# An AdaLN attention and mixture-of-experts layer: wider weighted sums shared with GpSimd, equal groups, and another order at the end

## The edit

The weighted sums go over 512 columns (both halves of the queries) in one matmul. In 15 of a block's 32 tiles GpSimd multiplies a quarter of the queries by the reciprocal sums and adds them up in `pool_sum`, and TensorE leaves them out; once a block TensorE adds `pool_sum` to `R` with four matmuls. The groups become eight of four blocks (184 jobs). The last group's jobs all lie behind the last scores, in three sets of buffers that lie in the ring `E`, with their first and second layers interleaved. The last four blocks are gathered and normalised in buffers of their own, two pieces of work by VectorE and GpSimd that were a loop over one buffer; the blocks of the group before are gathered behind the last scores as well.

```diff
+QUARTER = POS // 4
+SHARED = [tile % 2 == 1 and tile < TILES - 1 for tile in range(TILES)]
+SHARES = sum(SHARED)
...
-GROUP_SIZES = (4, 4, 4, 4, 4, 4, 3, 2, 1, 1, 1)
+GROUP_SIZES = (4,) * 8
...
+TAIL_SETS = 3
...
-    for g in range(NG):
+    for g in range(NG - 1):
...
+    jobs = range(FIRST_JOB[NG - 1], FIRST_JOB[NG])
+    assert tile <= NT
+    tile = NT + TABLE_READY + 2
+    order = [("xT", jobs[0]), ("xT", jobs[1]), ("U", jobs[0])]
+    for j in jobs:
+        order += [("U", j + 1)] * (j + 1 in jobs) + [("xT", j + 2)] * (j + 2 in jobs) + [("Y", j)]
+    for kind, n in order:
+        at[kind, n] = tile
+        tile += 1
...
+def job_set(j):
+    return (0, j) if j < TAIL_JOB else (1 + (j - TAIL_JOB) % TAIL_SETS, (j - TAIL_JOB) // TAIL_SETS)
+def job_before(j):
+    n = j - 1 if j < TAIL_JOB else j - TAIL_SETS
+    return n if n >= 0 and job_set(n)[0] == job_set(j)[0] else None
+def stores_to(j):
+    return [sum(job_set(n)[0] == k for n in range(j + 1)) for k in range(1 + TAIL_SETS)]
...
-    for b in range(BLOCKS):
-        done = JOB_AT["Y", FIRST_JOB[GROUP_OF[b] + 1] - 1] + 3
-        free = max(done, free)
+    for b in range(FIRST_BLOCK[NG - 1]):
+        g = GROUP_OF[b]
+        free = max(free, JOB_AT["Y", FIRST_JOB[g + 1] - 1] + 3, NT + TABLE_READY + 3 if g == NG - 2 else 0)
...
+def shares_to(T):
+    b, tile = divmod(T, TILES)
+    return SHARES * b + sum(SHARED[:tile + 1])
...
-        w1s = sb("w1s", [P, 2, FF])
-        w2s = sb("w2s", [P, NF, D])
-        bias_s = [sb(f"bias_s{n}", [P, NF + D]) for n in range(2)]
-        xs = sb("xs", [P, D])
-        xT = sb("xT", [P, 2, P])
-        hid = sb("hid", [P, NF, P])
-        ysb = sb("ysb", [P, D])
+        def tail_part(n, first, shape):
+            return E[n][:, first:first + shape[0] * shape[1]].rearrange("p (a b) -> p a b", a=shape[0])
+        w1s = [sb("w1s", [P, 2, FF])[:, :, :]] + [tail_part(n, 0, (2, FF)) for n in range(TAIL_SETS)]
+        w2s = [sb("w2s", [P, NF, D])[:, :, :]] + [tail_part(n, 1024, (NF, D)) for n in range(TAIL_SETS)]
+        xs = [sb("xs", [P, D])[:, :]] + [E[n][:, 2048:2048 + D] for n in range(TAIL_SETS)]
+        xT = [sb("xT", [P, 2, P])[:, :, :]] + [tail_part(n, 2304, (2, P)) for n in range(TAIL_SETS)]
+        hid = [sb("hid", [P, NF, P])[:, :, :]] + [tail_part(n, 2560, (NF, P)) for n in range(TAIL_SETS)]
+        ysb = [sb("ysb", [P, D])[:, :]] + [E[n][:, 3072:3072 + D] for n in range(TAIL_SETS)]
+        bias_s = [sb(f"bias_s{n}", [P, NF + D])[:, :] for n in range(2)] + [E[n][:, 3328:3328 + NF + D] for n in range(TAIL_SETS)]
...
+        last_parts = [[tail_part(RING - 2 + n // 2, 2048 * (n % 2) + 512 * k, (2, D)) for k in range(4)] for n in range(GROUP_SIZES[NG - 1])]
...
+                if j == TAIL_JOB:
+                    sp.wait_ge(r_tile_done, NT)
+                row = row_reg[j] = sp.value_load(job_entry(j, 1), min_val=0, max_val=BUFS * BUF_ROWS - P)
+                e = expert_reg[j] = sp.value_load(job_entry(j, 0), min_val=0, max_val=NE - 1)
+                if prev is not None:
+                    wait_piece(sp, "xT", prev)
+                sp.dma_start(xs[k], sorted_dram[bass.ds(row, P), :]).then_inc(xs_in[k], 16)
+                if prev is not None:
+                    wait_piece(sp, "U", prev)
+                sp.dma_start(w1s[k], W1[bass.ds(e, 1), :, :].rearrange("e (k p) f -> p (e k) f", p=P)).then_inc(w1_in[k], 16)
...
-            def weighted(T, unit):
+            def weighted(T, e):
                 b, tile = divmod(T, TILES)
-                if unit == 0:
+                if e == 0:
                     pe.wait_ge(wsum_ready, T + 1)
-                h, e = unit // 2, unit % 2
+                heads = E[T % RING][:, :].rearrange("p (h q e r) -> p q e h r", h=2, q=4, e=2)
+                h = slice(1, 2) if e == 0 and SHARED[tile] else slice(0, 2)
                 for q in range(4):
-                    a0 = ((4 * h + q) * 2 + e) * ROWS
-                    last = pe.matmul(R[32 * q:32 * q + 32, h, :], wsum[T % 3][:, DH * (1 - e):DH * (3 - e)], E[T % RING][:, a0:a0 + ROWS],
-                                     start=(tile == 0 and unit == 0), stop=(tile == TILES - 1 and unit == 3), skip_group_check=True)
-                if unit == 3:
+                    last = pe.matmul(R[32 * q:32 * q + 32, h, :], wsum[T % 3][:, DH * (1 - e):DH * (3 - e)], heads[:, q, e, h, :],
+                                     start=(tile == 0 and e == 0), stop=(tile == TILES - 1 and e == 1), skip_group_check=True)
+                if e == 1:
                     last.then_inc(r_tile_done, 1)
+            def add_pool_sum(b):
+                pe.wait_ge(pool_added, SHARES * (b + 1))
+                for q in range(4):
+                    last = pe.matmul(R[32 * q:32 * q + 32, 0, :], ones_col[:, :], pool_sum[:, q * ROWS:(q + 1) * ROWS],
+                                     start=False, stop=True, skip_group_check=True)
+                last.then_inc(r_block_done, 1)
...
-                            for unit in range(4):
-                                weighted(T - 4, unit)
+                            weighted(T - 4, 0)
+                            weighted(T - 4, 1)
                         elif ch == 2:
                             weighted(T - 3, 0)
+                        elif ch == 3:
                             weighted(T - 3, 1)
-                        elif ch == 3:
-                            weighted(T - 3, 2)
-                            weighted(T - 3, 3)
+                    if tile == 2 and ch == 3 and 1 <= b <= BLOCKS:
+                        add_pool_sum(b - 1)
...
+                    if SHARED[(T - RING) % TILES]:
+                        dve.wait_ge(pool_added, shares_to(T - RING))
...
-                dve.wait_ge(r_tile_done, TILES * (b + 1))
+                dve.wait_ge(r_block_done, b + 1)
...
+            for n in range(GROUP_SIZES[NG - 1]):
+                mix_last(n)
+                if n > 0:
+                    normalise_last(n - 1)
+            normalise_last(GROUP_SIZES[NG - 1] - 1)
...
+            def add_tile(T):
+                part = E[T % RING][:, 0:2 * QUARTER].rearrange("p (c g e r) -> p c g e r", c=2, g=2, e=2)[:, :, :, 0, :]
+                sums = pool_sum[:, :].rearrange("p (c g r) -> p c g r", c=2, g=2)
+                b, tile = divmod(T, TILES)
+                n = shares_to(T)
+                if n > 1:
+                    pool.wait_ge(pool_added, n - 1)
+                if not any(SHARED[:tile]):
+                    if due(b):
+                        pool.wait_ge(r_block_done, b)
+                    pool.tensor_scalar(sums, part, rz[T % 3][:, :], 1.0, ALU.mult, ALU.mult).then_inc(pool_added, 1)
+                else:
+                    pool.tensor_scalar(part, part, rz[T % 3][:, :], 1.0, ALU.mult, ALU.mult).then_inc(pool_scaled, 1)
+                    pool.wait_ge(pool_scaled, n - 1 - b)
+                    pool.tensor_tensor(sums, sums, part, ALU.add).then_inc(pool_added, 1)
...
+            def gather_last(n):
+                b = FIRST_BLOCK[NG - 1] + n
+                if n == 0:
+                    for k, count in enumerate(stores_to(NJ - 1)):
+                        pool.wait_ge(y_stored[k], 16 * count)
+                for k in range(2):
+                    for t in range(2):
+                        pool.indirect_dma_start(last_parts[n][k][:, t, :], None, sorted_dram,
+                                                bass.IndirectOffsetOnAxis(ap=row_of[:, b, t, k:k + 1], axis=0)).then_inc(last_gathered[n], 16)
...
+                    if SHARED[(T - 2) % TILES]:
+                        add_tile(T - 2)
...
+            gather_last(0)
+            for n in range(1, GROUP_SIZES[NG - 1]):
+                gather_last(n)
+                deviation_last(n - 1)
+            deviation_last(GROUP_SIZES[NG - 1] - 1)
```

More of the change, by code:

```diff
@@ L200, in adaln_layer @@
               for n in ("one", "two", "out")}
+        last_st, last_mv, last_ve, last_rs, last_nm = (
+            [sb(f"last_{n}{k}", [P, 2, w] if w else [P, 2]) for k in range(GROUP_SIZES[NG - 1])]
+            for n, w in (("st", 6), ("mv", 2), ("ve", 0), ("rs", 0), ("nm", 0)))
         mhalf = sb("mhalf", [P, 2])
@@ L262, in adaln_layer @@
         x_in, x1_in = sem("x_in"), sem("x1_in")
-        xs_in, w1_in, w2_in, bias_in, y_stored = sem("xs_in"), sem("w1_in"), sem("w2_in"), [sem("bias_in0"), sem("bias_in1")], sem("y_stored")
+        xs_in, w1_in, w2_in, y_stored = ([sem(f"{n}{k}") for k in range(1 + TAIL_SETS)] for n in ("xs_in", "w1_in", "w2_in", "y_stored"))
+        bias_in = [sem(f"bias_in{k}") for k in range(2 + TAIL_SETS)]
+        last_kept_in = [sem(f"last_kept_in{n}") for n in range(GROUP_SIZES[NG - 1])]
+        last_gathered = [sem(f"last_gathered{n}") for n in range(GROUP_SIZES[NG - 1])]
+        last_link, last_mixed, last_centred, last_normed = sem("last_link"), sem("last_mixed"), sem("last_centred"), sem("last_normed")
```

(94 more changed lines are left out.)

61 lines of the change are left out of this document (41 added, 20 removed).

## The program it belongs to

```python
Q = (X @ Wq + bq).reshape(N, 16, L, 16) / 16      # K alike; V without the scale
scores = einsum('neax,nebx->neab', Q, K)
A = softmax(scores, axis=2)                       # normalised along a
Out = einsum('neab,neax->neax', A, V)             # the sum of A over b, times V
attn = Out.reshape(N, L, 256) @ Wo + bo
# feed-forward half: 8 experts, the best 2 for each row
logits = h @ Wg + bg
w = softmax(top 2 logits)
y = sum over the 2 of w * (relu(h @ W1[e] + b1[e]) @ W2[e] + b2[e]) + h
f = gamma * layernorm(y) + beta
```

## Where the time went without the edit

| What | Value |
|---|---|
| Time, median of 3 (lowest to highest) | 5929.33 us (5926.92 to 5934.4) |
| Profiled execution: its time, its span | 5924.37 us, 5922.4 us |
| Busy: PE, DVE, ACT, POOL | 5316.7 (90%), 5088.9 (86%), 4317.6 (73%), 2003.2 us (34%) |
| 4400 to 5500 us: PE, DVE busy; granted clock | 1051.80, 1002.47 us; 0.98 |
| 5500 to 5650 us: PE, DVE busy; granted clock | 114.50, 60.74 us; 0.84 |
| 5750 us to the end (173 us): PE, DVE busy; granted clock | 79.85, 7.84 us; 0.75 |
| Second-layer matmul instructions from 5700 us on | 152, 8 a job |
| Chain that ended last | PE 58%, DVE 19%, issue 10%, DMA 7%, SPq 5% |

### Its profile

One profiled execution on the slowest core, in us unless ns is written; L12 is line 12 of the kernel. 1 busy time (PEld: TensorE's weight loads), 2 busy tenths in 40 slices (PEclk: granted clock), 3 DMA queues, 4 the chain that ended last, 5 costly groups with the idle time before them and its releaser, 6 DMA issues.

```text
span 5922.4 us, 126567 instructions
## 1 busy us (share of the span) xinstructions
PE 5316.7 (90%) x48170; PEld 2560.7 (43%) x48170; DVE 5088.9 (86%) x10213; ACT 4317.6 (73%) x3491; POOL 2003.2 (34%) x3972
## 2 busy tenths in 40 slices
PE   3899999998999989998999999999899999999854
PEld 1333334453344434543344434444345444445543
DVE  3999998898988899989988999888999899999500
ACT  2888887787877777877877778777778777778511
POOL 1232332234522244223532345223543234434411
PEclk7999999999999999999999999999999999999877
DMA  4343224432444424243343413444243344443444
GB/s 114 85 109 70 31 44 90 93 90 55 81 105 93 85 52 97 87 90 71 76 96 87 98 53 73 109 89 90 49 94 90 86 105 108 100 104 105 138 147 130
DMA packets 526544, 528.53 MB, mean 89 GB/s; under 512 B 39792, under 2 KB 431728, under 8 KB 525936
## 3 DMA queue, kind: packets, MB, share of 16 engines
q1 hardware_dynamic: 513648, 486.87, 36.3%
q0 software_dynamic: 12288, 33.57, 1.7%
HBM read 390.65 MB, written 129.65 MB: 88 GB/s over the span
## 4 chain that ended last, share of the span: by engine, by line
PE 58%; DVE 19%; issue 10%; DMA 7%; SPq 5%; POOL 0%; ACT 0%; POOLq 0%; DVEq 0%; ACTq 0%
PE R L591 22%; PE S L580 20%; DVE E L715 17%; DMA xs<-sorted_dram 5%; PE M L554 5%; PE M L544 4%; PE M L505 3%; SPq L370 3%; DMA k_dram<-kparts 1%; PE S L554 1%; PE M L490 1%; PE M L514 1%; SPq L420 0%; SPq L419 0%; SPq L426 0%
## 5 line engine op out<-in xcount | busy, mean ns | idle before, releaser
L715 DVE TENSOR_SCALAR_CACHE_REDUCE E<-S 128x1024 f32<-128x1024 f32 x4096 | 4846.3, 1218 | 444.6 <-PE S L580 414.2
L640 ACT ACTIVATE E<-E,row_min 128x4096 f32<-128x4096 f32 x1024 | 3803.0, 3715 | 598.6 <-DVE row_min L722 598.2
L580 PE MATMUL S<-qT,kT 128*128 128x512 bf16 x8192 | 2398.3, 385 | 218.8 <-DVE E L715 175.4
L591 PE MATMUL R<-E,wsum 128*32 128x256 f32 x32768 | 2211.1, 389 | 0.0
L897 POOL TENSOR_TENSOR rz<-zsum,minus_one 128x1 f32<-128x1 f32 x1024 | 564.4, 551 | 3206.9 <-ACT E L640 3205.0
L591 PEld LDWEIGHTS R<-E,wsum 128*32 128x32 f32 x32768 | 864.6, 110 | 1233.0 <-issue 771.5
L580 PEld LDWEIGHTS S<-qT,kT 128*128 128x128 bf16 x8192 | 592.0, 98 | 1474.9 <-DVE E L715 723.9
L658 ACT ACTIVATE hid<-M,bias_s 128x128 f32<-128x128 f32 x724 | 206.3, 368 | 359.4 <-PE M L544 359.4
L544 PEld LDWEIGHTS M<-xT,w1s 128*128 128x128 f32 x2896 | 381.4, 193 | 51.2 <-issue 0.7
L554 PE MATMUL M<-w2s,hid 128*128 128x256 f32 x1448 | 380.4, 387 | 4.1 <-DMA w2s<-in_L_ffn_W 4.1
L544 PE MATMUL M<-xT,w1s 128*128 128x128 f32 x2896 | 382.5, 276 | 0.0
(11 more groups left out here) (179 smaller groups left out, 2599.9 us busy)
## 6 DMA issues: line engine op xcount, KB each, us to landing
w1s<-in_L_ffn_W SPq DMA_DIRECT2D x205, 512.0 KB, 3.9
w2s<-in_L_ffn_W SPq DMA_DIRECT2D x205, 512.0 KB
sorted_dram<-hid SPq DMA_DIRECT2D x12, 2816.0 KB, 18.3
qT<-q_dram SPq DMA_DIRECT2D x256, 128.0 KB, 9.4
kT<-k_dram SPq DMA_DIRECT2D x256, 128.0 KB, 10.2
bias_s<-bias_dram SPq DMA_DIRECT2D x205, 130.0 KB, 2.7
xs<-sorted_dram SPq DMA_DIRECT2D x205, 128.0 KB, 3.2
sorted_dram<-ysb SPq DMA_DIRECT2D x205, 128.0 KB
```

Source lines behind the costliest of these rows:

```text
L580: last = pe.matmul(S[n % 3][:, h, :], kT[b % 2][:, tile_cols(tile)], qT[b % 2][:, q0:q0 + 512], start=True, stop=True)
L591: last = pe.matmul(R[32 * q:32 * q + 32, h, :], wsum[T % 3][:, DH * (1 - e):DH * (3 - e)], E[T % RING][:, a0:a0 + ROWS], start=(tile == 0 ...
L640: nc.scalar.activation(E[T % RING][:, :], E[T % RING][:, :], ACT.Exp, bias=row_min[T % 3][:, :], scale=-1.0, accum_out=zsum[T % 3][:, :]). ...
L715: dve.tensor_scalar(E[T % RING][:, ch * CHUNK:(ch + 1) * CHUNK].rearrange("p (h n) -> p h n", h=2), S[n % 3][:, :, :], -1.0, None, ALU.mul ...
```

## Timing with the edit

The kernel now needs 2.6% less time.

The changed kernel takes 5775.68 us (median of 4, 5767.09 to 5778.13) against 5928.98 us; the ratio is 0.9737 with a 95% interval of 0.9721 to 0.9754. It is 2.6% faster, and less so than the range forecast.

The account below looks back on a forecast made before the run. TensorE was taken to bound heavy tiles, VectorE the rest. About 235 us back, less 1 us x 32 and 50 us of stalls, made 150 us net; the tail gave 120 to 150 us: 5640 us, range 5540 to 5770.

Parts of the forecast that it names:

- The tail: After the last scores: about 360 us becomes 240 us (60 ahead, 23 jobs at 6.5, 30 behind), 120 to 150 us less.
- the three sets: Job buffers in the tail: with loads no longer in the way, about 6.5 us a job instead of some 10 us.
- The wide sums: TensorE's weighted sums in the main phase: half the instructions, same columns, 0.12 us off a burst, 108 of 235 us.
- The columns left out: TensorE in shared tiles of the main phase: half of one burst goes, about 0.4 us a tile, some 94 us.
- the block's extra sum: Main phase, once a block: adding GpSimd's sums costs about 1 us x 32.
- The stalls by GpSimd: Main phase, 480 shared tiles: 3.6 us of GpSimd work each, ahead of what other engines await; 50 us charged.
- The sharing as a whole: Main phase: columns left out, less the block's extra sum and GpSimd's stalls, 94 - 32 - 50 = 12 us.
- Fewer jobs in the main phase: Heavy tiles there fall from about 500 to 450; 50 x 0.65 us gained, 33 us.
- two limits: Main phase: TensorE bounds tiles with a heavy side piece (5.66 us), VectorE the others near 5.0 us.

## Looking back

### Why the prediction was wrong

The direction and the total of the tail (the stretch behind the last scores) were right; the size in the main phase ahead of it was not. The forecast was 5640 us (5540 to 5770); measured were 5776 us.

**The main cause of the measured outcome** is the new end with the equal groups. After the last scores the kernel takes 244.9 us instead of 370.7 us, 125.8 of the 148.4 us that the profiled executions differ by. By the traces, 23 expert jobs lie there instead of 33, and ten jobs at the old 10.4 us each are 104 us; each job left takes 5.9 us instead of 10.4, worth another 104 us; the wait for the first job costs 73 us and what follows the last one 10 us more. With equal groups, the new end and wide sums, but nothing shared with GpSimd, the kernel took 5786 us: 144 of the 153 us, without GpSimd's help. No run took the groups and the new end apart, nor the three buffer sets from the order of the layers.

**The tail: right in the total, partly by luck in its terms.** 120 to 150 us were forecast, 125.8 measured. The after side was summed from 60 us ahead of the jobs, 23 jobs at 6.5 us (150 us) and 30 us behind. Measured were 73, 136 and 37 us, so the misses cancelled. The forecast also gave the three sets the credit for taking loads out of the way, and the chain does not bear that out. Before, a job's `xs` was free 7 us before its next load was issued; the load stood in SyncE's queue behind the store of the last result, and it still stands behind a store in the changed kernel. In two jobs compared, 11.1 and 6.8 us long, 1.9 of the 4.3 us saved are TensorE's matmuls at the full clock.

**The wide sums: the failed step.** The prediction took 0.12 us off each burst, since the matmuls are halved, which is 108 of its 235 us in the main phase. With the wide sums alone the kernel took 5929.8 us against 5930.2 (ratio 1.0004, 0.9994 to 1.0013). A burst fills the same 1.00 us with 8 instructions of 611 ns as with 16 of 389 ns. The rows of before showed bursts at one width only; nothing in them said that instructions, and not columns, cost the time. The Trainium skill, TensorEngine Tiling (Array Packing), section Instruction Overhead, states about 60 cycles of overhead for each matmul. Read as time added to each, this would have made halving their number pay; the run with wide sums alone shows no such gain.

**The columns left out: right in kind, and worth more than forecast.** Where GpSimd takes a quarter, TensorE's burst lasts 0.57 instead of 1.00 us. The forecast counted 0.42 us in about 225 tiles with a heavy side piece, some 94 us, and took 32 us off for the block's extra sum. With GpSimd's part left out and the columns still spared, the kernel took 5693 us against 5786: 93 us, the extra sum included (that sum was busy for 19.7 us in all, not 32). The columns spared are some 206 us of TensorE's time in 480 tiles, so only about half of it shortened the kernel. When TensorE also left out one full burst in each of those tiles (480 us by the burst's length, 339 us less busy), only 66 us more came back, and VectorE was busy for 4981 of 5271 us. The granted clock fell to 0.95 in that run, and no run parts its share.

**The stalls by GpSimd: right in kind, too small.** 50 us were charged. Leaving its work on the 480 tiles out (1.12 us of scaling and 2.39 us of adding, 3.5 us together, near the 3.6 us forecast) saved 83 us; doing it for nothing beside an unrelieved TensorE cost 60 us. (The forecast's 0.3 us for scaling 256 columns does not stand in its row, which shows 476 ns; one instruction over 1024 columns took 1118 ns.) The trace shows one way: GpSimd works through its queue in order, so the 0.55 us reciprocal that the next weights need stood behind 3.5 us of scaling and adding and 2.2 us of splits, and TensorE began its burst 1.67 us late. TensorE's waits for `wsum` were 85.2 us in the changed kernel and 60.6 us with the unused work, close to the two costs. But moving the shared tiles from odd to even places cut this wait to 65.9 us and ScalarE's wait for the split of k from 63.6 to 1.5 us, and the time stayed at 5780 us. So that GpSimd's work costs 83 us is shown; through which waits it does is not.

**The sharing as a whole: right by luck.** The forecast's terms give 94 - 32 - 50 = 12 us; measured were 93 - 83 = 10 us, with both sides some 30 us larger than forecast.

**Fewer jobs in the main phase: half the forecast.** The forecast took heavy pieces from about 500 to 450, and 50 times 0.65 us made 33 us. The last scores came 16 us earlier with nothing shared. The trace of before has 172 jobs in the main phase, two heavy pieces each, and 128 other heavy pieces: 472, not 500. So 22 went, and 22 times 0.65 us is 14 us.

The sum in the prediction's own terms: wide sums 108 forecast and 0 measured; columns and block sum 62 and 93; jobs 33 and 16; stalls -50 and -83. That is 153 us forecast and 26 us found, against 23 us in the traces. That the main phase has two limits (TensorE in the heavy tiles, VectorE in the rest) fits the runs, but the floor lay higher than forecast: even the kernel with the most sums left out needed 5271 us for 1024 tiles, 5.15 us a tile, where the forecast had 5.0 us. One cost is not in the forecast at all: in the changed kernel TensorE stopped 21 times for one late load, 187.8 us together. That can account for nearly half of VectorE's 405 us of idle time there; no run took it away.

The Trainium skill, SBUF — State Buffer, section Who interferes with whom, says that a VectorE instruction with at most one SBUF input, outside the two-port modes, does not contend with GpSimd. The trace agrees: VectorE's copy of a chunk, which reads PSUM, took 1218 ns with GpSimd 34% busy and 1218 ns with it 61% busy. So GpSimd's cost does not come from a slower copy.

### What to carry to other kernels

Before crediting a change that halves the instructions and keeps the columns, ask whether the burst's length follows the instructions or the columns; if the rows show one width only, give it a chance and not a sum. Moving work from the limiting engine to an idle one is worth at most the room up to the next engine's busy time, and here less: 10 us of some 400. Count against it the delay of the small instructions that stand behind the moved work in an in-order queue, and not only the busy share of that engine. Where the end of a kernel runs job by job, look in the chain of waits for what stands ahead of each load in its queue before giving it more buffers, and count how many jobs the change leaves there.

### What the runs showed of the hardware

TensorE's second layer of a job, 8 matmul instructions, took 3.43 us in the tail before, where the granted clock was 0.50 (the 1.2 GHz level), and 1.74 us in the tail after at a granted clock of 1.00 (2.4 GHz). The two stretches, before and after, in the columns of the stretches above:

```profile
5574.01:5577.44 3.43, 3.43 (x11) 2.71 (x10) 0.00 (x0) 0.38 (x1) 2.94 (x7) 0.50 0.26 99
```

```profile
5627.46:5629.20 1.74, 1.73 (x9) 1.18 (x7) 0.00 (x0) 0.38 (x1) 1.19 (x1) 1.00 1.05 388
```

Before, TensorE stood still for a load of `xs` ahead of nearly every job. Between 5600 and 5700 us the granted clock was 0.77 on average; in the job stretch of the changed kernel, from 5604.6 to 5716.4 us, it was 0.94 (over the whole tail, 0.76 and 0.81). So a part of the faster pace is the clock, which the forecast had not counted on; no run parts it from the rest of the new end. With less work for TensorE in the main phase the granted clock fell a little as well, from 0.98 to 0.95 with 480 more bursts left out.

The late load is a cost that the change left alone: TensorE stopped 21 times for about 9 us each for `xs` (187.8 us in the changed kernel, 164.9 us before), which the timeline shows issued behind the 16 loads of qT and kT. A stop costs more than its length: behind one that ended at 3054.75 us the granted clock was 0.50 from there to 3059 us, and a full burst took 1.94 us instead of 1.07.
